# The fourteen constant matmuls of the first two steps left out

## What was changed

Six calls of `keep_clock` are taken out of TensorE's list, with 2, 2, 4, 2, 2 and 2 matmuls. The first four stand in the first step, the last two in the second. The calls ahead of the first step and those in `drain` stay.

```diff
                 transpose_x(1)
-                keep_clock(2, W0)
                 gates_part(0)
                 project_qkv(1)
-                keep_clock(2, W0)
                 subtract_max(0, 0, 0)
                 subtract_max(0, 0, 1)
-                keep_clock(4, W0)
                 wait(pe, probs_ready, 0, PARTS, 2)
                 scores(0, 1)
...
                 gates_part(1)
-                keep_clock(2, W0)
                 subtract_max(0, 1, 0)
...
                 subtract_max(0, 1, 1)
-                keep_clock(2, W0)
                 weigh_values(0, 1, 0)
...
                 transpose_x(2)
-                keep_clock(2, W0)
                 transpose_o(0)
```

## The computation

```
mod = (silu(c) @ wmod).reshape(8, 6, 1, 128)         # sa, ca, ga, sb, cb, gb
ga, gb = sign * max(abs, 0.25) of their part of mod
h = layernorm(x) * (1 + ca) + sa
q, k, v = h @ W_qkv.T                                # 16 heads of 8
scores = q @ k.T / sqrt(8), masked to |i - j| <= 32
x = x + ga * ((softmax(scores) @ v) @ W_o.T)
h = layernorm(x) * (1 + cb) + sb
x = x + gb * sum over the token's 2 experts of weight * (silu(h @ G.T) * (h @ U.T)) @ D.T
```

## The kernel as it stood

| | us |
|---|---|
| median of 3 runs | 164.49 |
| the three runs | 163.42, 164.49, 164.84 |
| the profiled execution | 165.0 |
| its span, first to last instruction | 162.9 |
| TensorE busy | 152.3 |
| VectorE busy | 128.2 |
| ScalarE busy | 87.7 |
| GpSimd busy | 61.9 |

### Its profile

How to read it: one execution, slowest core, us unless ns; L and a number is a source line. 1 busy time by engine, 2 the same in 40 slices (tenths; PEclk the granted TensorE clock), 3 DMA queues, 4 the chain that set the end, 5 groups by cost and what they waited for, 6 DMA issues and landing times.

```text
span 162.9 us, 5117 instructions
## 1 busy us (share of the span) xinstructions
PE 152.3 (93%) x1984; PEld 125.8 (77%) x1984; DVE 128.2 (79%) x337; ACT 87.7 (54%) x172; POOL 61.9 (38%) x126
## 2 busy tenths in 40 slices
PE   6899999888799999999999999999999988989993
PEld 2488678777688799988998899888888766865773
DVE  3438494875879999999999999896888998468962
ACT  3125635645856493749374937483466436605740
POOL 6420030116110836083608360842334355128360
PEclk9999999999999999999999999999999999999999
DMA  5853544025202500350035003410250010010002
GB/s 142 218 188 45 57 46 55 2 36 37 66 0 36 32 4 2 68 34 4 0 68 32 4 0 66 32 7 29 39 32 4 5 31 0 4 34 0 0 0 64
DMA packets 47430, 6.21 MB, mean 38 GB/s; under 512 B 42416, under 2 KB 47024, under 8 KB 47408
## 3 DMA queue, kind: packets, MB, share of 16 engines
q1 hardware_dynamic: 47264, 5.90, 23.4%
q10 hardware_dynamic: 144, 0.00, 0.0%
HBM read 3.81 MB, written 2.10 MB: 36 GB/s over the span
## 4 chain that ended last, share of the span: by engine, by line
PE 75%; DVE 11%; issue 6%; ACT 5%; POOL 1%; DVEq 0%; ACTq 0%; POOLq 0%
PE ps L773 13%; PE ps L742 11%; PE ps L815 7%; PE ps L757 5%; PE ps L808 4%; PE ps L797 4%; PE ps L865 4%; PE ps L799 3%; PE ps L798 3%; PE ps L727 3%; PE ps L719 2%; PE ps L728 2%; PE ps L730 2%; PE ps L839 2%; DVE blkmax L1142 2%
## 5 line engine op out<-in xcount | busy, mean ns | idle before, releaser
L1142 DVE TRANSPOSE_TENSOR_REDUCE blkmax<-ps 128x44 f32<-128x1408 f32 x16 | 26.3, 1643 | 8.9 <-PE ps L749 8.9
L533 ACT ACTIVATE probs<-ps 128x704 f32<-128x704 f32 x32 | 22.7, 754 | 7.0 <-PE ps L757 7.0
L773 PE MATMUL ps<-probs,v_bd 128*36 128x64 f32 (+2 forms) x640 | 23.8, 227 | 1.0 <-ACT probs L533 0.5
L773 PEld LDWEIGHTS ps<-probs,v_bd 128*36 128x36 f32 x640 | 21.1, 113 | 4.7 <-issue 1.8
L742 PE MATMUL ps<-q_sb,k_bd 32*128 32x96 f32 (+2 forms) x640 | 21.3, 274 | 0.3 <-ACT probs L533 0.3
L742 PEld LDWEIGHTS ps<-q_sb,k_bd 32*128 32x128 f32 x640 | 19.3, 186 | 2.4 <-ACT probs L533 0.8
L325 POOL TENSOR_SCALAR veps<-mv 128x2 f32<-128x2 f32 x16 | 3.6, 228 | 41.1 <-DVE mv L1117 40.9
L357 POOL TENSOR_TENSOR act_w<-act,cw 128x512 f32<-128x512 f32 x15 | 15.8, 1059 | 6.4 <-issue 4.3
L757 PE MATMUL ps<-shift,quad_ones 128*128 128x384 f32 x64 | 16.8, 366 | 0.8 <-DVE shift L1159 0.8
L815 PE MATMUL ps<-wd_sb,act_t 128*128 128x128 f32 x128 | 17.1, 280 | 0.2
L815 PEld LDWEIGHTS ps<-wd_sb,act_t 128*128 128x128 f32 x128 | 15.4, 191 | 1.4 <-ACT act_t L558 1.1
(11 more groups left out here) (109 smaller groups left out, 292.2 us busy)
## 6 DMA issues: line engine op xcount, KB each, us to landing
x_sb<-x SPq DMA_DIRECT2D x8, 128.0 KB, 3.6
v_spill<-v_sb SPq DMA_DIRECT2D x8, 128.0 KB, 2.3
v_bd<-v_spill SPq DMA_DIRECT2D x32, 32.0 KB, 3.0
out<-out_sb SPq DMA_DIRECT2D x7, 128.0 KB, 1.9
wgu_sb<-w_gu SPq DMA_DIRECT2D x1, 512.0 KB, 4.5
wm_sb<-wmod SPq DMA_DIRECT2D x1, 256.0 KB, 4.0
wd_sb<-w_down SPq DMA_DIRECT2D x1, 256.0 KB, 6.4
con<-consts SPq DMA_DIRECT2D x1, 244.0 KB, 2.9
```

Source lines behind the costliest of these rows:

```text
L533: nc.scalar.activation(probs[:, t, hgs, cols], ps[:, hgs, cols], ACT.Exp, scale=float(DH) ** -0.5).then_inc(probs_ready, 1)
L773: last = nc.tensor.matmul(ps[p0:p0 + VW, OB, c0 + lo * KB:c0 + (hi + 1) * KB], v_bd[:, i % VB, kb, hg, :], view(probs[:, t, hg, at:at + 1] ...
L1142: nc.vector.tensor_reduce(blkmax[:, t, :, live(t):live(t) + LIVE], view(ps[:, 0, live(t) * KB:live(t) * KB + 1], [[BANK, NHG], [KB, LIVE], ...
```

## Forecast, written ahead of the run

TensorE, busy 152.3 of 162.9 us, was taken as the bound, with eight of the fourteen matmuls on the path. 0.13 + 0.43 + 0.14 + 0.43 = 1.13 us off 164.49 gave 163.4 us, range 162.4 to 165.5.

## Timing with the edit

Faster: a run takes 0.65% less time than it did.

Over 20 runs of each kernel the median went from 164.43 to 163.55 us. The ratio is 0.9935, with a 95% interval of 0.991 to 0.996: 0.65% less, under the 1% that the prediction allowed for scatter, but clear of no change. It leaves out the two runs of each kernel that lie over 1.5% above its fastest. The forecast was 163.4. The profiled executions differ by more, 165.0 against 162.27 us, and their spans by 162.9 - 160.2 = 2.7. Of that, 1.49 us lie ahead of `scores(0, 0)`, where the two kernels are the same: in this execution the clock of TensorE rose earlier. So the two traces are compared from the first product of `scores(0, 0)` on.

What follows compares the result with a forecast made beforehand.

Steps and rivals of the forecast that it cites:

- Which of the fourteen count: Eight constant matmuls at four places lie on the path; four before scores(0, 1) and two behind a second subtraction are hidden.
- First place: Pair ahead of gates_part(0), at 14.08: project_qkv(1) then waits for h_t, so 0.13 of 0.43 us comes off.
- Second place: Pair at 16.71, ahead of the first shift subtractions: neither shift is waited for, so the full 0.43 us comes off.
- Third place: Pair at 22.89, ahead of subtract_max(0, 1, 0): the subtraction then waits for its shift, so 0.14 of 0.43 us comes off.
- Fourth place: Pair at 29.19, between transpose_x(2) and transpose_o(0): project_qkv(2) moves with o_n, so the full 0.43 us comes off.
- The term that the prediction put at zero with 0.2 us to spare: At weigh_values(0, 0, 0): v_bd lands at 19.6, the matmul comes at 19.8, so nothing is lost.
- the second rival: Late v_bd, ScalarE or VectorE takes part of the gain back: gain 0.70 us, time 163.8 us; chance 0.13.
- The clock's rival: The new idle gap before scores(0, 1) drops TensorE's clock: 164.7 to 167.3 us, 166.0 in the middle; chance 0.15.

Runs made afterwards that it cites:

- the third place alone: Kernel before without only the two constant matmuls ahead of subtract_max(0, 1, 0); one execution 169.94 us, stage 25.29 us, clock rose late.
- the 2.27 us: Kernel after with scores(0, 1) made to wait for gate_row too, lengthening TensorE's gap ahead of it from 1.14 us; stage 23.74 us.
- 4.54 us: Kernel after with scores(0, 1) made to wait for GpSimd's shift of sequence 2, lengthening the gap ahead of it; stage 27.18 us.

## Looking back

### Why the prediction was right

*Which of the fourteen count.* Eight of the fourteen on the path, six not: shown by the stage of the two kernels that take one part each, 21.29 and 22.34.

*First place*, forecast 0.13. From the end of the transposes to the start of L728 the chain took 15.84 - 14.08 = 1.76 us and takes 14.19 - 12.59 = 1.60; alone, the place brought 0.14. The two passes behind the wait took the 0.70 that was read from the second step, and their weight load started with them (the row of 13.49), not ahead of them.

*Second place*, forecast 0.43. From 15.84 to the exponential at 17.53 it was 1.69 us, and from 14.19 to 15.46 it is 1.27: 0.42.

*Third place*, forecast 0.14. From the end of the gates to the exponential it was 23.71 - 22.89 = 0.82 and is 21.55 - 20.87 = 0.68: 0.14. The 0.62 of the earlier trace rows were 0.63. From `scores(0, 1)` to the exponential the kernel after takes 21.55 - 16.91 = 4.64 us, as the third place alone does, for 4.72. The shift hangs on the scores, by way of VectorE, and not on the gates, so by itself the place is worth 0.08; the 0.14 counted from the gates makes up for what `weigh_values` lost ahead of them. Of the four terms it is the one furthest off.

*Fourth place*, forecast 0.43. From the start of `transpose_x(2)` to the projection it was 30.88 - 28.76 = 2.12 us in the chain and is 28.29 - 26.59 = 1.70: 0.42. ScalarE was not late for `scores(1, 1)`.

The sum as measured: 0.16 + 0.42 + 0.14 + 0.42 = 1.14, less 0.04 at `weigh_values`, which takes 19.78 - 18.37 = 1.41 us in the chain for 1.37; the stage says 1.11, the forecast 1.13. That the sum comes so near is in part luck: the 0.03 that the forecast had too little at the first place stands against this loss. The term that the prediction put at zero with 0.2 us to spare was the closest of all: v_bd landed at 18.2, the matmul started at 18.34, and in two other profiles with the change it waited 0.18 and 0.21 us. The cost was as the second rival had it in kind and smaller in size, because the third place gives back what is lost there: the stages were 21.29 and 21.32, 0.06 and 0.09 over.

*The clock's rival* did not come in any of the seven profiles with the gap. The evidence against it, the subtractions behind the gap of 1.01 us in the earlier trace rows, was a short look: behind the 2.27 us the scores still took 1.34 before the fall, and those subtractions end 1.4 us behind their gap. Better evidence was the granted clock, at 9 in every slice of the earlier trace rows. For the runs without a profile the rival is not ruled out. In eight of the 20 of the kernel after the mean granted clock is 0.989 or 0.99, and seven of those lie in its upper group; of the 71 of before it is so in eight. It does not look like the work of this gap: the two kernels that leave out only the six have the gap and no such run in 22, and the kernel without the eight has the gap covered and two in ten. Counting all kernels with six runs or more, it goes with the eight: 18 of 72 runs without them, 8 of 105 with them. No trace of such a run was kept, so what fell, and where, stays open.

The Trainium skill (TensorE: Matmul & The Clock Gate, section "Loop structure matters more than you think") names a long wait for a DMA ahead of every matmul as what makes TensorE go cold. The granted clock of 0.50 behind the gaps of 2.27 and 4.54 us agrees with that in kind; that a gap of 1 us would do it, as the prediction read the section, it does not say, and the seven profiles do not show it.

*The median* moved by 0.88 us and the ratio says 0.65%, 1.07 us. From 164.43 the forecast of 163.4 is 1.03, between the two, and the runs cannot tell them apart. That the median came so near to 163.4 is partly luck, since it lies in the upper group of both kernels: with four more of the 20 runs in the lower group it would have been below 162.6.

### What to carry to other kernels

A filler instruction is worth what the next instruction then waits for, not its own length: of eight matmuls on the chain with 1.72 us, 1.11 came off, because two of the four places only found the next wait behind the old one. Read at each place when the other operands are ready, and add that a matmul behind a wait costs more than one that is fed without a stop (0.70 for 0.44, 0.63 for 0.36). Where the start of a kernel depends on when the clock rises, measure a change by the length of a stage inside one trace, or by spans of runs from the same group; whole-run ratios of ten runs were off by half a percent for an edit that does nothing.

### What the hardware showed unasked

The moment of the rise is not fixed. With the same first instructions, TensorE was at 2.4 GHz by 6.6 us in the profile after (its first transposes take 0.41 us, in the one of 169.94 us 0.66), some time after the 9.53 of the earlier trace rows in that before, and at 19.9 in one execution of 169.94 us. The granted clock read 1.00 in all of them until a fall had happened, so it does not show the low level that these kernels start at; only the durations do. From the fall behind the longer gaps on it showed 0.50, and 1.00 again after the rise.

The two gaps ahead of the first scores, 0.6 us each, seem to be what delays the rise: with three more constant matmuls in them the kernel after came to 162.66 and 162.52 us for 163.55, which was timed apart from them, and its runs lost their long end. The spans say it more clearly: without the filling 40 of 71 runs of before lie at 162.3 us and above, with it, and with or without the six, none of 24 lies above 161.8. Of the 30 filled runs with the eight left out 27 lie at 160.8 or below, and the other three, of 161.2 to 161.8, are the only ones with a mean granted clock of 0.989. The intervals of the ratios still touch, so how much the filling is worth stays open. That constant matmuls may pay before the rise while they cost behind it had not been expected.
